# Strips 6 and 7 are projected as one pair, and that pair's loads take an order of their own

## The edit

Pair 3 (strips 6 and 7) is projected by `project_wide` and has its part in the loops of all engines that run over `WIDE` to `WIDE_END`. The ten loads of pair 3 are written out in the order `FIRST_WIDE` of (strip, chunk); what each of them waits for is as before. Loads of pair 4 now wait for the projection as the pairs after it did.

```diff
-WIDE, WIDE_END = 4, PAIRS - 1
+WIDE, WIDE_END = 3, PAIRS - 1
+
+FIRST_WIDE = ((0, 0), (0, 1), (0, 2), (0, 3), (1, 0), (1, 1), (1, 2), (0, 4), (1, 3), (1, 4))
...
+                def load_next(i, b, c, released_by):
+                    sp.wait_ge(projected[released_by][c], i * TURN)
+                    if c < ROWS4:
+                        sp.wait_ge(turned[b][c], i * TURN)
+                    else:
+                        sp.wait_ge(last_moved[b], i * TURN)
+                    load(b, c, (i * 2 + b) * W)
+
                 def load_pair(i, released_by):
                     for b in range(2):
                         for c in range(CHUNKS):
-                            sp.wait_ge(projected[released_by(b)][c], i * TURN)
-                            if c < ROWS4:
-                                sp.wait_ge(turned[b][c], i * TURN)
-                            else:
-                                sp.wait_ge(last_moved[b], i * TURN)
-                            load(b, c, (i * 2 + b) * W)
-
-                with sp.Fori(1, WIDE + 1) as i:
+                            load_next(i, b, c, released_by(b))
+
+                with sp.Fori(1, WIDE) as i:
                     load_pair(i, lambda b: b)
+
+                for b, c in FIRST_WIDE:
+                    load_next(WIDE, b, c, b)
 
                 with sp.Fori(WIDE + 1, PAIRS) as i:
                     load_pair(i, lambda b: 0)
```

## The program it belongs to

```python
h = maximum(layernorm(x), 0)                                   # x: 5120 x 64
u = par_u[0] * par_u[1] * (diag_u[:, None] * h[:2048] @ W_u) + h[:2048]
i = par_i[0] * par_i[1] * (diag_i[:, None] * h[2048:] @ W_i) + h[2048:]
e = concatenate([u, i])                                        # 5120 x 64
g = adj @ (adj.T @ e)                                          # adj: 5120 x 5120, fp32
out = x + (layernorm of g) * ln_gamma + ln_beta + h
```

## The kernel as it stood

| what | value |
|---|---|
| time, median of 3 runs | 383.6 us (383.52 to 383.67) |
| the profiled execution's own time | 383.6 us |
| its span in the trace | 381.8 us |
| TensorE (PE) busy | 368.2 us, 96% of the span |
| VectorE (DVE) busy | 276.1 us, 72% |
| ScalarE (ACT) busy | 214.4 us, 56% |
| GpSimd (POOL) busy | 160.1 us, 42% |
| the queue of the big loads | 107.55 MB, 88.2% of the 16 engines' span |
| mean granted TensorE clock | 0.996 |

### One profiled run, no edit

One profiled execution on the slowest core, in us unless ns is written; L12 is line 12 of the kernel. 1 busy time (PEld: TensorE's weight loads), 2 busy tenths in 40 slices (PEclk: granted clock), 3 DMA queues, 4 the chain that ended last, 5 costly groups with the idle time before them and its releaser, 6 DMA issues.

```text
span 381.8 us, 9918 instructions
## 1 busy us (share of the span) xinstructions
PE 368.2 (96%) x4094; PEld 168.5 (44%) x4094; DVE 276.1 (72%) x270; ACT 214.4 (56%) x423; POOL 160.1 (42%) x165
## 2 busy tenths in 40 slices
PE   6898999999999999999999999999999999999992
PEld 6753545554545463334333333333343333635441
DVE  5997775998777676914992797299459928987436
ACT  4828755848546728128904960792388059573232
POOL 3899723614516426156024605150642336057005
PEclk9999999999999999999999999999999999999998
DMA  7999999999999999992999599979959995920003
GB/s 235 352 349 348 348 349 349 348 350 347 349 348 348 348 348 348 347 324 74 330 347 348 183 350 348 291 238 348 348 175 354 349 348 178 348 64 2 3 2 139
DMA packets 106080, 107.92 MB, mean 283 GB/s; under 512 B 2376, under 2 KB 104776, under 8 KB 106056
## 3 DMA queue, kind: packets, MB, share of 16 engines
q1 hardware_dynamic: 105760, 107.55, 88.2%
q10 hardware_dynamic: 296, 0.02, 0.1%
HBM read 106.25 MB, written 1.31 MB: 282 GB/s over the span
## 4 chain that ended last, share of the span: by engine, by line
PE 89%; SPq 4%; DMA 4%; DVE 2%; ACT 0%; issue 0%
PE banks L729 37%; PE banks L717 23%; PE banks L699 20%; PE banks L741 9%; DMA a_in<-in_adj_dram 4%; SPq L245 3%; DVE a_in L634 1%; PE banks L804 1%; SPq L237 1%; DVE var L626 0%; SPq L241 0%; SPq L240 0%; ACT a_in L463 0%; DVE a_in L638 0%; DVE a_in L621 0%
## 5 line engine op out<-in xcount | busy, mean ns | idle before, releaser
L546 DVE STREAM_TRANSPOSE at<-a_in 128x1024 f32<-128x1024 f32 x160 | 183.7, 1211 | 30.2 <-issue 23.2
L299 POOL TENSOR_TENSOR moved<-a_in,zero_sb 32x512 f32<-32x512 f32 x120 | 123.9, 1032 | 187.6 <-DMA a_in<-in_adj_dram 179.9
L729 PE MATMUL banks<-at,t_rep 32*64 32x512 f32 x2560 | 140.9, 589 | 0.0
L412 ACT COPY moved<-a_in 32x512 f32<-32x512 f32 x200 | 123.1, 616 | 20.9 <-DMA a_in<-in_adj_dram 16.1
L729 PEld LDWEIGHTS banks<-at,t_rep 32*64 32x64 f32 x2560 | 55.4, 132 | 83.7 <-issue 82.9
L699 PE MATMUL banks<-a_in,e_sb 128*64 128x256 f32 x800 | 88.8, 380 | 1.9 <-DMA a_in<-in_adj_dram 1.9
L717 PE MATMUL banks<-a_in,e_sb 128*64 128x512 f32 x400 | 86.7, 592 | 0.0
L424 ACT COPY tT_q<-tT_sb 32x256 f32<-32x256 f32 x160 | 64.5, 403 | 21.2 <-DVE tT_sb L559 17.7
L699 PEld LDWEIGHTS banks<-a_in,e_sb 128*64 128x64 f32 x800 | 56.5, 137 | 36.8 <-issue 6.6
L417 ACT COPY tT_hi<-banks 64x256 f32<-64x256 f32 x20 | 7.4, 369 | 98.2 <-PE banks L717 65.7
L717 PEld LDWEIGHTS banks<-a_in,e_sb 128*64 128x64 f32 x400 | 28.5, 137 | 57.4 <-issue 57.4
(11 more groups left out here) (51 smaller groups left out, 92.9 us busy)
## 6 DMA issues: line engine op xcount, KB each, us to landing
a_in<-in_adj_dram SPq DMA_DIRECT2D x100, 1024.0 KB, 9.8
resid<-in_x_dram SPq DMA_DIRECT2D x5, 256.0 KB, 4.0
out_dram<-a_in SPq DMA_DIRECT2D x5, 256.0 KB, 2.0
at<-in_L_gnn_W_u_dram SPq DMA_DIRECT2D x2, 16.0 KB, 3.5
at<-in_L_gnn_W_i_dram SPq DMA_DIRECT2D x2, 16.0 KB, 3.1
at<-in_L_gnn_par_u_dram ACTq DMA_DIRECT2D x1, 0.0 KB
at<-in_L_gnn_par_i_dram ACTq DMA_DIRECT2D x1, 0.0 KB
at<-in_L_gnn_diag_u_dram ACTq DMA_DIRECT2D x1, 8.0 KB, 3.9
```

The source lines that it names most:

```text
L299: gp.tensor_tensor(dst, src, zero, ALU.subtract).then_inc(last_moved[b], 1)
L412: s.copy(dst, src).then_inc(last_moved[b], 1)
L546: v.transpose(dst, src).then_inc(turned[b][g], TURN // 2)
L729: ins = t.matmul(acc[h * D:(h + 1) * D, a, :], t_rep[a * Q:(a + 1) * Q, b, (k - a) % KQ, :], rows, start=(begin and k == 0), stop=(end and ...
```

## Expected

The prediction took TensorE's own work to set the time, unless a load comes late. From 383.6 us it took off 0.4 us for the cheaper projections, with loads in time: 383.2 us, range 382.9 to 384.0 us.

## Timing with the edit

The edit hardly moved the run time (+0.17%).

The changed kernel takes 384.39 us (median of 22 runs, 384.13 to 384.97) against 383.70 us before (22 runs, 383.18 to 384.85): a ratio of 1.0017, 95% interval 1.001 to 1.0023, so 0.7 us slower.

The account below looks back on a forecast made before the run.

Parts of the forecast that it names:

- What is removed: Projections of pairs 3 and 4 on TensorE: 17.57 + 17.32 us becomes 17.32 + 17.17 us, 0.40 us less.
- Each load is in time, the fourth by only 0.4 us.: Pair 3's second strip: chunks land near 114.3 to 129.5 us, each before TensorE wants it; the fourth 126.5 against 126.9 us.
- The release of the buffers: Buffers for pair 3's reordered loads: strip 5's turns end at about 106.2 and 111.2 us, eight or more us before landings.
- The strongest way to the other side: Pair 3: queue gap or loads 2 us later, TensorE waits 1.6 us at the fourth chunk, 384.8 us; chance of slower 0.11.

Follow-up runs that it names:

- half a load: The changed kernel with the first load of pair 3 bringing only half of its rows, so the later nine come 1.5 us sooner; 383.29 us, ratio 0.9985.

## Afterwards

### Why the prediction was wrong

**The main cause.** The kernel became 0.7 us slower because TensorE waited 0.82 us, and lost 1.04 us in all, for one chunk in the first wide projection. The chunk was late because of a 16 KB fetch of TensorE's own code. TensorE's loop over the narrow pairs runs one pass where it ran two, and so this fetch came at 107.7 us and not at 142.4 us; it held one of the 16 parts of each load behind it back by 1.5 us. With one pass of that loop written out in the kernel before, and no load touched, the fetch also came at 107 us and the same load landed at 109.6 instead of 108.2 us. With the loads and the order of the changed kernel, and a program shorter by 432 matmuls and as many weight loads, there is no fetch between 79 and 124 us, the wait is gone, and the kernel takes 383.45 us, 0.9991 of the kernel before (0.9981 to 1.0), against 1.0017 for the change.

- **What is removed: right.** I forecast that pair 3's two narrow projections (17.57 us) and pair 4's wide one (17.32 us) become two wide ones of 17.32 and 17.17 us, 0.40 us less. Where the wait was taken away, by shorter code or by loads 1.5 us earlier, these two took 17.32 and 17.17 us, and with the shorter code the stretch up to the second wide projection behind them came out 0.44 us shorter (69.49 against 69.93 us).
- **The step that failed: "Each load is in time, the fourth by only 0.4 us."** I carried the landing times of the kernel before, 3.0 us apart, into a program whose code had changed, and so had the fourth chunk of the pair's second strip land at 126.5 us. But the landing times depend on when the program fetches its own code. That chunk was wanted at 127.3 us and landed at 128.0 us. The sum had no term for the fetch, and the kernel before showed its size just past the stretch that I read: a step of 4.4 us between two landings at 145.8 us.
- **The release of the buffers: right.** I forecast that the chunks' buffers come free early enough for the new order. With the order of loads changed alone, the pair's ten loads landed at the times of before, within 0.2 us (384.20 us, ratio 1.001, interval 1.0 to 1.0021). The new order is no part of the lateness.
- **The strongest way to the other side: right in kind.** I named loads 2 us later than counted and a wait of 1.6 us, for 384.8 us; they were 1.5 us later, the wait 0.82 us, and the time 384.4 us. But I put the chance at 0.11 and ended the range at 384.0 us, on a margin of 0.4 us that I had worked out myself and not tested against the lateness that the trace held.
- **What I missed again afterwards.** For the kernel before with nothing but one pass of TensorE's loop written out I expected no change in time, since no chunk was short in pair 3. It took 385.17 us, ratio 1.0036: the added code put a fetch of 2.1 us on the first load after a pause in the queue at 181 us, and TensorE waited 1.2 us until 187.5 us. There is little slack there: in the kernel before the first load of the second strip of pairs 5 to 8 landed only 0.7 to 0.8 us before TensorE took it up (185.6 against 186.45 us in pair 5).

What stays open: why it is the ninth fetch that meets an engine already late. In each of the five profiles that have it under a full queue (before, changed, order alone, loop written out, half a load) the step stands at that one, which would fit fetches going round eight engines. The tenth fetch fits this too: in the changed kernel, at 118.5 us, it held a second part back by 1.5 us (two parts of load 7 landed at 121.8 and 122.0 us, the other 14 by 120.1 us) and the last part came no later. But no run tested this. Near 298 us two of the six profiles, that with the order changed alone and that with half a load, have a step of 4.5 us with no fetch at all, and what makes those is open too.

### What to carry to other kernels

When loads fill the queue and the margin of a chunk is below about 1.5 us, the lateness that one fetch left here, count the code fetches as traffic: look where the landings of the kernel before make a step, and ask whether the change moves that step by making a loop shorter or writing code out. A load is as late as the last of its 16 parts, so the mean rate (348 GB/s without the step, 351 with it) says nothing of it. Rolling code into a loop can be worth more than the change itself: here it brought 1.0 us against a gain of 0.4 us.

### What the runs showed of the hardware that was not expected

- One 16 KB packet of the instruction queue took 1.15 us beside a full queue of loads, and 2.1 us in one case at 181 us. The lag of 1.4 to 1.5 us that it left in one of the 16 parts stayed for as long as the queue was full: in the changed kernel from 110.0 to 142.9 us.
- In the changed kernel eight fetches between 22 and 98 us made the last part of a load later only once, at the first; the ninth added as much again. After the queue had run empty and the parts were level, a fetch at 326.9 us made a step of 4.4 us once more.
- Starting a wide projection again after a wait of 0.82 us cost TensorE 0.22 us beyond the wait.
